# Distance attention with head pairs in row halves, bf16 rows of squared lengths, and weights by ln and a squared sigmoid

**Trace summary.** One profiled execution on the slowest core, in us unless ns is written; L12 is line 12 of the kernel. 1 busy time (PEld: TensorE's weight loads), 2 busy tenths in 40 slices (PEclk: granted clock), 3 DMA queues, 4 the chain that ended last, 5 costly groups with the idle time before them and its releaser, 6 DMA issues. The chain is left out here.

```text
span 2757.5 us, 30159 instructions
## 1 busy us (share of the span) xinstructions
PE 2143.0 (78%) x10123; PEld 1111.6 (40%) x10123; DVE 1872.3 (68%) x3832; ACT 1618.7 (59%) x1706; POOL 1015.9 (37%) x704
## 2 busy tenths in 40 slices
PE   7999989999989999995036437887878786868785
PEld 3334343433434343432025314554545454545453
DVE  6677767777677777763962235766767776767675
ACT  3777877778677876773014225555655555655563
POOL 3545554555455554546038601111212121212121
PEclk8999999999998999998559858897989898989897
DMA  3200000000000000002028579999999999999992
GB/s 86 62 1 12 1 11 2 1 12 1 12 1 12 1 13 1 1 9 63 0 57 174 92 182 301 291 310 281 294 290 284 277 299 277 294 270 303 284 294 68
DMA packets 299652, 359.98 MB, mean 131 GB/s; under 512 B 50246, under 2 KB 167276, under 8 KB 299500
## 3 DMA queue, kind: packets, MB, share of 16 engines
q1 hardware_dynamic: 221420, 217.26, 29.2%
q10 hardware_dynamic: 69632, 134.50, 15.4%
q0 software_dynamic: 8448, 6.30, 1.7%
HBM read 187.60 MB, written 169.87 MB: 130 GB/s over the span
## 5 line engine op out<-in xcount | busy, mean ns | idle before, releaser
L245 PE MATMUL ps<-a_QA,a_KA 66*128 66x512 f32 x1024 | 528.8, 647 | 48.8 <-DVE a_S L421 44.2
L1183 POOL TENSOR_SCALAR x<-x,c_MX 128x512 f32<-128x512 f32 x128 | 200.5, 1566 | 927.2 <-DVE c_MX L1532 927.2
L514 POOL TENSOR_TENSOR a_W<-a_S 128x1024 f32<-128x1024 f32 x128 | 306.0, 2391 | 474.3 <-issue 345.9
L1532 DVE CUSTOM_DVE_ANT_0 x<-ps,c_SK 128x512 f32<-128x512 f32 x512 | 333.5, 686 | 180.2 <-DMA c_SK<-shift_dram 101.1
L1373 ACT ACTIVATE c_EX<-ps,eps_cols 128x1024 f32<-128x1024 f32 x256 | 284.9, 1113 | 263.5 <-PE ps L1275 190.5
L466 ACT ACTIVATE a_S<-a_S,eps_cols 128x2048 f32<-128x2048 f32 x128 | 254.2, 2000 | 288.1 <-DVE a_S L421 287.8
L1360 ACT ACTIVATE c_U<-ps 128x512 f32<-128x512 f32 x512 | 279.9, 596 | 202.1 <-PE ps L1256 131.7
L421 DVE TENSOR_SCALAR a_S<-ps 128x1024 f32<-128x1024 f32 x256 | 312.5, 1221 | 74.7 <-PE ps L245 71.1
L1275 PE MATMUL ps<-ident,x 128*128 128x128 f32 x2048 | 299.5, 295 | 80.2 <-issue 40.0
L245 PEld LDWEIGHTS ps<-a_QA,a_KA 66*128 66x128 f32 x1024 | 209.5, 208 | 324.8 <-issue 249.7
L1275 PEld LDWEIGHTS ps<-ident,x 128*128 128x128 f32 x2048 | 261.0, 153 | 151.5 <-issue 93.0
(11 more groups left out here) (225 smaller groups left out, 2914.2 us busy)
## 6 DMA issues: line engine op xcount, KB each, us to landing
shift_dram<-c_U ACTq DMA_DIRECT2D x256, 513.0 KB, 8.8
c_SK<-shift_dram SPq DMA_DIRECT2D x128, 1024.0 KB, 11.4
stack_dram<-c_PART SPq DMA_DIRECT2D x150, 128.0 KB
e_W<-in_L_ffn_W SPq DMA_DIRECT2D x48, 256.0 KB, 3.4
j_A<-acc_dram SPq DMA_DIRECT2D x32, 256.0 KB, 10.8
acc_dram<-zeros SPq DMA_DIRECT2D x24, 256.0 KB, 3.6
c_QV<-stack_dram SPq DMA_DIRECT2D x32, 192.0 KB, 11.5
c_QU<-stack_dram SPq DMA_DIRECT2D x32, 192.0 KB, 11.3
```

The costliest lines, as they stand in the source:

```text
L245: t = e.matmul(score_ps[n % 2][:, j, :], d.KA[:, s, h, sl * P:(sl + 1) * P], d.QA[:, s, h, :], start=True, stop=True)
L514: e.tensor_tensor(d.W2[:, :, :], d.S[:, s, h, 0:2, :], d.S[:, s, h, 2:4, :], ALU.add).then_inc(d.pairs_summed, 1)
L1532: e.tensor_tensor_reduce(c.TS[:, s, n, :], c.c_ps[n % 2], c.SK[:, w % NK, n, :], 1.0, -3.0e38, ALU.add, ALU.max, c.MX[:, s, n:n + 1]).then ...
```

**Old kernel.**

| | before |
|---|---|
| time, median of 3 runs | 2759.17 us (2757.01 to 2770.36) |
| profiled execution, its time and its span | 2759.31 us, 2757.5 us |
| 400 to 800 us (all of it in the first stage): PE busy | 364.05 us |
| DVE busy | 292.02 us |
| ACT busy | 298.68 us |
| POOL busy | 206.29 us |
| granted TensorE clock in that stretch | 0.94 of full speed |

**Reference program.**

```python
P = X @ W_in + b_in                    # split per head into Q, K, V, G of width 64
d2 = q2[..., :, None] + k2[..., None, :] - 2.0 * qk
W = jnp.power(EPS + jnp.sqrt(jnp.maximum(d2, 0.0)), -2)        # EPS = 1e-4
W = W / (EPS + jnp.sum(W, axis=-1, keepdims=True))
H = G * jnp.einsum('hbts,hbse->hbte', W, V)
out = H @ W_out + b_out
```

**Patch.** Queries and keys of two heads lie in one tile (QP, KP), one head in rows 0 to 63 and one in rows 64 to 127; one step of distances makes two slices of both heads. The squared lengths are split into three bf16 parts each, and their six rows (three of lengths, three of ones) are a second, small bf16 matmul into the same bank. Sixteen copies per unit put these rows in place instead of four. The weight is made as the square of sigmoid(-ln(d2)/2 + ln(1e-4)), scaled: ScalarE takes ln and sigmoid, GpSimd squares, and the scale 1e8 is in the gate and in the sum's inverse. TensorE sums all four slices of all four heads into one bank of 4 x 32 rows; the inverse is made once per unit, and eight copies spread it over the partitions of two tiles. Squares of Q and K move from VectorE and GpSimd to ScalarE. The orders of pieces are new, and the division and the output projection come one unit later.

```diff
     def rows(u):
+
         s = u % 2
-        e.wait_ge(d.prj_read, PRJ["rows", u] + 1)
-        if u == 0:
-            e.wait_ge(d.const_made, 1)
+        e.wait_ge(d.rows_made, 2 * u + 2)
         if u >= 2:
-            e.wait_ge(d.scores_made, 8 * (u - 1))
-        for part, dst, landed in ((0, d.QA, d.q2_in), (1, d.KA, d.k2_in)):
-            row = E0 + part
+            e.wait_ge(d.scores_made, 4 * (u - 1))
+        for part, dst in ((0, d.QR), (1, d.KR)):
             for pr in range(2):
-                at = 32 * (2 * part + pr)
-                e.dma_start(dst[row:row + 1, s, 2 * pr:2 * pr + 2, :].rearrange("a g t -> a (g t)"),
-                            d.sums_out[at:at + 2, :]).then_inc(landed, 16)
+                for odd in range(2):
+                    at = 32 * (2 * part + pr) + 3 * odd
+                    for j in range(2):
+                        to = 64 * odd + 32 * j + 3 * part
+                        e.dma_start(dst[to:to + 3, s, pr, :], d.R[at:at + 3, :]).then_inc(d.rows_in[s], 16)
+
+    def spread(u):
+
+        e.wait_ge(d.inverted, u + 1)
+        if u:
+            e.wait_ge(d.divided, 2 * u + 1)
+        for h in range(G):
+            for j in range(2):
+                to = 64 * (h % 2) + 32 * j
+                e.dma_start(d.RR[to:to + 32, h // 2, :], d.RC[32 * h:32 * h + 32, :]).then_inc(d.spread, 16)
 
+        if 2 <= u < UNITS + 2:
+            spread(u - 2)
+        b = out_batch(u - 1) - 1
...
-    def distances(u, h, half):
-        s, n = u % 2, 8 * u + 2 * h + half
-        if h == 0 and half == 0:
-            e.wait_ge(d.q2_in, 32 * (u + 1))
-            e.wait_ge(d.k2_in, 32 * (u + 1))
-        if n >= 2:
-            e.wait_ge(d.clamped, n - 1)
+    def distances(u, step):
+        s, pr, half = u % 2, step // 2, step % 2
+        if step == 0:
+            e.wait_ge(d.rows_in[s], 16 * ROWS_DMAS * (u // 2 + 1))
+        for odd in range(2):
+            if u or step:
+                e.wait_ge(d.clamped, 2 * (4 * u + step) - 1 + odd)
+            for j in range(2):
+                at = 64 * odd + 32 * j
+                sl = 2 * half + j
+                e.matmul(score_ps[odd][:, j, :], d.KR[at:at + 6, s, pr, sl * P:(sl + 1) * P], d.QR[at:at + 6, s, pr, :],
+                         start=True, stop=False)
         for j in range(2):
             sl = 2 * half + j
-            t = e.matmul(score_ps[n % 2][:, j, :], d.KA[:, s, h, sl * P:(sl + 1) * P], d.QA[:, s, h, :],
-                         start=True, stop=True)
+            for odd in range(2):
+                t = e.matmul(score_ps[odd][:, j, :], d.KP[halves[odd], s, pr, sl * P:(sl + 1) * P],
+                             d.QP[halves[odd], s, pr, :], start=False, stop=True)
         t.then_inc(d.scores_made, 1)
...
-        e.wait_ge(d.weights_made, 4 * u + 2 * pr + 2)
         if u or pr:
             e.wait_ge(d.gated, 2 * u + pr)
         for n in range(NT):
+            if n % 2 == 0:
+                e.wait_ge(d.squared, 8 * u + 4 * pr + n + 2)
             for odd in range(2):
                 h = 2 * pr + odd
                 t = e.matmul(values[halves[odd], :], d.V[:, s, n, h, :], d.S[:, s, h, n, :],
                              start=n == 0, stop=n == NT - 1)
         t.then_inc(d.values_applied, 1)
-        e.wait_ge(d.summed, 4 * u + 2 * pr + 2)
-        if u or pr:
-            e.wait_ge(d.sums_logged, 2 * u + pr)
-        for odd in range(2):
-            e.matmul(sums[halves[odd], :], k.ones[:, 0:E0], d.WS[:, 2 * pr + odd, :], start=True, stop=True
-                     ).then_inc(d.sums_made, 1)
+
+    def sum_weights(u):
+        if u:
+            e.wait_ge(d.sums_logged, u)
+        for n in range(NT):
+            for h in range(G):
+                t = e.matmul(sums[32 * h:32 * h + 32, :], k.ones[:, 0:32], d.S[:, u % 2, h, n, :],
+                             start=n == 0, stop=n == NT - 1)
+        t.then_inc(d.sums_made, 1)
 
...
     for pr in range(2):
-        for part in (0, 1, 3):
-            piece(("project", 0, pr, part))
+        project(("q", 0, pr), 0)
+        project(("k", 0, pr), 1)
     square_rows(0)
     project_values(0)
-    for u in range(UNITS + 2):
-        pieces = dist_pieces(u)
-        if u < UNITS:
-            for h in range(G):
-                for half in range(2):
-                    distances(u, h, half)
-                    if pieces:
-                        piece(pieces.pop(0))
-        for p in pieces:
-            piece(p)
-        if ends(u):
-            project_out(ends(u) - 1)
-        if 0 < u <= UNITS:
+    for u in range(UNITS + 3):
+        now, before, after = u < UNITS, 0 < u <= UNITS, u + 1 < UNITS
+        if after and (u + 1) % NG == 0:
+            turn_x((u + 1) // NG)
+        if now:
+            distances(u, 0)
+        if after:
+            for pr in range(2):
+                project(("q", u + 1, pr), 0)
+                project(("k", u + 1, pr), 1)
+        if now:
+            distances(u, 1)
+        if before:
+            project(("gate", u - 1, 0), 3)
             apply_pair(u - 1, 0)
-        if u + 1 < UNITS:
+        if now:
+            distances(u, 2)
+        if before:
+            project(("gate", u - 1, 1), 3)
+        if after:
             square_rows(u + 1)
-        if 0 < u <= UNITS:
+        if now:
+            distances(u, 3)
+        if before:
             apply_pair(u - 1, 1)
-        if u + 1 < UNITS:
+            sum_weights(u - 1)
+        if after:
             project_values(u + 1)
+        if out_batch(u):
+            project_out(out_batch(u) - 1)
 
...
+    def keep_queries(u, pr):
+        q = 2 * (u % NG) + pr
+        bank = bank_of(("q", u, pr))
+        if u >= 2 and pr == 0:
+            e.wait_ge(d.scores_made, 4 * (u - 1))
+        e.tensor_scalar(d.QP[:, u % 2, pr, :], bank, d.bcol[:, q, 0:1], None, ALU.add).then_inc(d.prj_read, 1)
+    def keep_gate(u, pr):
+        q = 2 * (u % NG) + pr
+        e.tensor_scalar(d.GT[:, pr, :], bank_of(("gate", u, pr)), d.bcol[:, q, 3:4], POW_EPS ** -2,
+                        ALU.add, ALU.mult).then_inc(d.prj_read, 1)
+
+    def clamp(u, step):
+        s, pr, half = u % 2, step // 2, step % 2
+        if step == 0 and u >= 2:
+            e.wait_ge(d.sums_made, u - 1)
+        e.wait_ge(d.scores_made, 4 * u + step + 1)
         for odd in range(2):
-            rows = slice(E0 * odd, E0 * odd + E0)
-            if part == 0:
-                t = e.tensor_scalar(d.QA[0:E0, s, 2 * pr + odd, :], bank[rows, :], d.bcol[rows, q, 0:1], None, ALU.add)
-            else:
-                t = e.tensor_scalar(d.KA[0:E0, s, 2 * pr + odd, :], bank[rows, :], -2.0, d.bk2[rows, q:q + 1],
-                                    ALU.mult, ALU.add)
-        t.then_inc(d.prj_read, 1)
-        if part == 1:
-            e.wait_ge(d.prj_read, PRJ[p] + 1)
-            if u and pr == 0:
-                e.wait_ge(d.prj_made, PRJ["rows", u - 1] + 1)
-            for odd in range(2):
-                src = d.KA[0:E0, s, 2 * pr + odd, :]
-                e.tensor_tensor(d.SQ[E0 * odd:E0 * odd + E0, 1, pr, :], src, src, ALU.mult).then_inc(d.k_squared, 1)
-
-    def square_rows(u):
+            e.tensor_scalar(d.S[:, s, 2 * pr + odd, 2 * half:2 * half + 2, :], score_ps[odd][:, :, :], TINY, None,
+                            ALU.max).then_inc(d.clamped, 1)
+
+    def rows_rest(u):
         bank = bank_of(("rows", u))
+        e.wait_ge(d.hi_made, u + 1)
+        e.scalar_tensor_tensor(d.res[:, :], d.hi[:, :], d.cut[:, 0:1], bank, ALU.mult, ALU.add).then_inc(d.prj_read, 1)
+
+    def rows_parts(u):
+        e.wait_ge(d.mid_made, u + 1)
         if u:
-            e.wait_ge(d.q2_in, 32 * u)
-            e.wait_ge(d.k2_in, 32 * u)
-        e.tensor_copy(d.sums_out[:, :], bank).then_inc(d.prj_read, 1)
-
-    def project_values(u):
+            e.wait_ge(d.rows_in[(u - 1) % 2], 16 * ROWS_DMAS * ((u - 1) // 2 + 1))
+        e.scalar_tensor_tensor(d.R[:, :], d.mid[:, :], d.cut[:, 1:2], d.res[:, :], ALU.mult, ALU.add
+                               ).then_inc(d.rows_made, 2)
...
     def gate(u, pr):
-        e.wait_ge(d.values_applied, 2 * u + pr + 1)
-        e.wait_ge(d.prj_read, PRJ["project", u, pr, 3] + 1)
-        if pr == 0 and u % NG == 0 and u:
-            e.wait_ge(d.prj_made, PRJ["out", u // NG - 1] + 1)
-        e.tensor_tensor(d.HT[:, 2 * (u % NG) + pr, :], values, d.GT[:, u % 3, pr, :], ALU.mult).then_inc(d.gated, 1)
-
-    def divide(u, pr):
-        ht = d.HT[:, 2 * (u % NG) + pr, :]
-        e.wait_ge(d.inverted, 2 * u + pr + 1)
-        e.wait_ge(d.gated, 2 * u + pr + 1)
-        e.tensor_tensor(ht, ht, d.RR[:, pr, :], ALU.mult).then_inc(d.divided, 1)
+        n = 2 * u + pr
+        e.wait_ge(d.values_applied, n + 1)
+        e.wait_ge(d.prj_read, PRJ["gate", u, pr] + 1)
+        if u >= 5 and pr == 0:
+            e.wait_ge(d.prj_made, PRJ["out", (u - 5) // NG] + 1)
+        e.tensor_tensor(d.HT[:, n % NHT, :], values, d.GT[:, pr, :], ALU.mult).then_inc(d.gated, 1)
+
```

(332 more changed lines are left out.)

94 lines of the change are left out of this document (14 added, 80 removed).

**Outcome.** Change in run time: +2.4%.

The kernel with the change takes 2827.49 us (median of 4 runs, 2822.43 to 2833.24); the kernel before took 2760.61 us in the same comparison. The ratio is 1.0237 with a 95% interval of 1.0202 to 1.0272: it is slower, by about 67 us. The profiled execution has a span of 2820.6 us.

A forecast was written before the change was run, and what follows sets the result against it. The prediction took the first stage's chain to bound the kernel: 24 + 13 = 37 us per unit, about 38.7 with the lower clock. 72 us over 32 units plus some 10 for the drain gave 2840 us, 8 in 10 between 2700 and 2950.

The forecast's parts named there:

- TensorE's own gain: First stage, per unit: distance matmuls fall from 13.8 to about 8 us, TensorE's own work from about 33 to about 28.5.
- The chain behind the last value matmul: Unit's end: last gate, VectorE step, sixteen copy issues (9.3 us) and landing (2 us) take about 13 us before the next unit.
- The chain from a unit's first distance up to that end: Unit's first distance to last value matmul's end: 24 us of distance steps, projections, gates, values, rows and waiting.
- The reason given: Four distance steps of 2 us each wait for the previous step's clamp, since a step fills all four score banks.
- The clock: TensorE restarts at a lower clock after each pause, lengthening a first-stage unit from 37 to about 38.7 us.
- the two terms of the final sum: First-stage loss: 32 units x 2.25 = 72 us more, plus some 10 us for the longer drain.
- The drain: End of the first stage: a longer drain was to add some 10 us.
- The term for the units: First stage's 32 units: each about 38.7 us instead of 36.45, 32 x 2.25 = 72 us more.
- The way to be faster: Small-copy issues at half the price bring a unit to about 34 us, time to 2685 us; chance of faster 0.2.

**Why the prediction was right.**

The forecast was 2840 us, slower, in a range of 2700 to 2950; 2827.49 us was measured. The main cause of the loss is the one it named: the next unit's first distance waits for sixteen row copies issued one after the other by one queue, 212.0 us of TensorE idle time in the stage where the wait for row copies was 2.7 us before, more than the 160 us of distances that the change saves. With only four of the sixteen copies the kernel took 2563.47 us (ratio to the kernel before 0.9325); with all sixteen on two queues, 2679.22 us (0.9742); with the rows made earlier but all copies on one queue, 2715.89 us (0.9873); and the kernel before with twelve copies added took 2933.6 us in its one execution. Each changes the copies, their queue or their start, hardly anything else, and the time follows.

- TensorE's own gain came, somewhat smaller than forecast (the distances of a unit were to fall from 13.8 to 8 us). Two heads run side by side in row halves: eight passes of 64 rows take 1.99 us, where four passes of 66 rows took 1.88. The Trainium skill, in "TensorE: Matmul & The Clock Gate", Part 3 on packing small matmuls, says that matmuls in different row groups run at the same time; the trace agrees, with these 1.99 us. A step of distances with its bf16 rows takes about 2.3 us (0.33 + 1.99) where 2 was counted, so a unit's four take 9.3 us, and the sums of four heads 3.64 us where 3.4 was counted.
- The chain behind the last value matmul was forecast at about 13 us. From that matmul's end (618.09 us) to the next unit (631.68) it is 13.6. Two parts of it are off in opposite ways: one issue takes 0.69 us, not 0.58, so sixteen take 11.0 and not 9.3; and the next matmul starts 1.08 us behind the last issue, not 2.
- The chain from a unit's first distance up to that end was forecast at 24 us. It is 25.0 us in a unit that starts at full clock (593.13 to 618.09) and 27.0 in one that starts behind a pause (631.68 to 658.65). The reason given, that each step of distances is held by the clamp of the step before, hardly shows: TensorE waited 6.3 us for clamps before the bf16 matmuls in the whole stage.
- The clock was forecast to cost 1.7 us per unit. Behind a 7.45 us pause of TensorE eight passes take 3.79 us, twice their time: that is the lower level, 1.2 GHz. Over the stage the same matmuls take 52.5 us more of TensorE's busy time, 1.6 per unit, than in the kernel with four copies, whose granted clock stays at 1.00. Not all of that is new: between 400 and 1000 us the granted clock was 0.94 before the change and 0.91 after it.
- Mis-sized, and in opposite ways, are the two terms of the final sum. Units were to cost 72 us more (38.7 against 36.45 each); they cost 44.3 (a mean of 40.02 against 38.59). The drain, the end of the stage behind the last unit's first distance, was to cost some 10 us; it cost 16.4, and a later start of the first unit 5.8. That fits the order, which has one more round, since division and output projection come one unit later; no run isolates it, but with four copies, too, that end takes 70.5 us (1028.94 to 1099.4), where it was 57.9 before the change.
- The term for the units is also partly luck, since the forecast left out the output projection. Most units take 40.47 us after the change (631.68 to 672.15), 4.0 more than the 36.45 read from one unit of before, where 2.25 was forecast. But before the change the units around the output projection were the long ones, 43.2 and 40.4 us here (first distances of three units, the projection at 698.83 in the first of them):

```profile
674.55 2.08 PE L245 MATMUL ps<-a_QA,a_KA 66*128 66x512 f32 x4
...
698.83 7.31 PE L276 MATMUL ps<-a_W_out,a_HT 128*128 128x128 f32 x64
...
717.78 1.88 PE L245 MATMUL ps<-a_QA,a_KA 66*128 66x512 f32 x4
...
758.16 1.88 PE L245 MATMUL ps<-a_QA,a_KA 66*128 66x512 f32 x4
```

  After the change the projection fills the pause, and the unit behind it takes 38.55 us, the shortest of four.
- The way to be faster, issues at half the price (2685 us), is nearly what sixteen copies on two queues gave: 2679.22 us, timed where the kernel before took 2746.78 us, 14 less than in the comparison that gave 2827.49.
- The Trainium skill, in "DMA: Bandwidth & Descriptors", section "Issuing engines are not separate DMA queues", says that a second issuing engine saves only the time to initiate a DMA, which is usually small beside the DMA itself. The first half agrees: with two queues the copies and their bytes are the same, and the issues take about 6 us side by side instead of 11.0. The second half does not fit sixteen copies of 3 KB in a row: their issues take 11.0 us, the waiting matmul starts 1.08 us behind the last, and a second queue brought the stage's end forward by 136.6 us.

**What to carry to other kernels.**

A rearrangement that takes work off the busiest engine can leave it waiting: here TensorE's distances fell by 160 us over the stage, and a wait of 212 us grew out of many small copies. Price small copies by the time to issue them, one after the other on their queue, and see where in the cycle they may begin and what waits for the last. Take the length of a repeated unit as the mean over a stage, since a single one read from a timeline was off by 2 us of 38.6 here: work that comes in every fourth unit only was not in it.

**What the runs showed of the hardware.**

- An issue of one small copy costs 0.57 to 0.59 us on the SyncE queue for one or two rows, 0.68 to 0.69 for three rows, and 0.62 for 32 rows of 2 KB (eight in 4.98 us), so the price does not go by the bytes; with SyncE and ScalarE issuing at the same time, three rows cost 0.76 and 0.72.
- VectorE instructions that read and write SBUF only became shorter on average with no change of shape: the division by the sums went from 1.247 to 0.687 us, the normalisation from 0.932 to 0.340 us (its median was 0.342 before; a few took up to 1.976), while the clamp, which reads PSUM, stayed at 1.22. Before, the long ones ran beside additions on GpSimd: a division of 1.68 us starts at 635.97 us of the timeline, and GpSimd is busy from 634.74 to 637.10. Of the 64 divisions of the kernel before, the 17 with no GpSimd instruction beside them took 0.67 to 0.69 us, and 30 of the other 47 took 1.55 to 2.38. After, the divisions come where GpSimd is idle: at 613.74 us, with GpSimd idle from 600 to 624. The Trainium skill, in "SBUF — State Buffer", section "Who interferes with whom", says that a VectorE instruction with two SBUF inputs contends with a GpSimd instruction that reads SBUF; the division's numbers agree, though no run isolates it. What the shorter instructions are worth in time no run shows.
- On GpSimd the product of a 128x1024 tile with itself, in place, took 1.89 us on average, where the sum of two such tiles took 2.39.
